# A two-layer attention and expert kernel: attention stacks read a round later, two causal stacks, and own orders for the first and last rounds

## What was changed

The reads of the first attention's stack (fw, fr, fs) and f_val get a stage "stack" one round behind "pre". All later stages move back by one round. The causal stack's read (qkr) gets a stage "cstack" right before "core", and there are two causal stacks instead of three; the values keep three buffers. The DRAM copies of the terms are doubled, so that a write waits only for the read of two items before. x_in has four buffers; z_f, xz, x_ct and x_sq have three; z_n has two. ScalarE's queue issues the loads of the weights at its start, where SyncE did so after its first round. The tile's row is loaded once and kept for its store. There are four orders: for the rounds before the first causal scores, for the rest of layer 1, for layer 2, and for the rounds from 64 on.

```diff
-RING = 3
+RING = 2
+V_RING = 3
-LAG = {"load": -1, "pre": 0, "first": 1, "pro": 2, "core": 4, "post": 5, "sort": 6, "tile": None, "fetch": None}
+LAG = {"load": -1, "pre": 0, "stack": 1, "first": 2, "pro": 3, "cstack": 4, "core": 5, "post": 6, "sort": 7, "tile": None, "fetch": None}
-        ("pre", "f_mom f_rstd f_norm f_nat f_val f_xz xc xc_cp sqx hs sh f_h f_r f_m f_l fw fr fs bzt bt"),
+        ("pre", "f_mom f_rstd f_norm f_nat f_xz xc xc_cp sqx hs sh f_h f_r f_m f_l bzt bt"),
+        ("stack", "fw fr fs f_val"),
+        ("cstack", "qkr"),
-        ("pro", "p_mom p_rstd p_norm zt lat l_mom l_rstd l_norm q rq lt k rk v qk_s qk_h qk_r qk_m qk_l qkw qkr"),
+        ("pro", "p_mom p_rstd p_norm zt lat l_mom l_rstd l_norm q rq lt k rk v qk_s qk_h qk_r qk_m qk_l qkw"),
...
+ORDER_START = {
+    "pe": "tu0 f0 tt0 cq0 f1 td0 cpv1 f2 tu1 cq1 lg zt td1 f3 cq2 rank cot1 tu2 y cq3 lat cnt cq4 xc cq5 f4 q ck0 at "
+          "cot0 f5 ck1 cpv0 mt lt fpv0 ck2 bt f6 tt1 k f7 tt2 fot0 v td2 ck3 fpv1 ck4 hs fot1 bzt ck5 xt",
...
+    "sp": "xload ts0 gl tl0 keep ts1 tl1 ts2 fw tl2 md fr fs qkr park",
 ORDER_A = {
-    "pe": "cq0 tt0 tt1 cpv1 f0 f1 tu0 cq1 zt cq2 xc lat f2 td0 f3 cq3 tu1 q cq4 f4 fpv0 rank lt tt2 cq5 bzt f5 k mt "
-          "cnt f6 f7 td1 cot1 fot0 hs at ck0 y ck1 tu2 ck2 v bt fpv1 xt ck3 lg ck4 cpv0 ck5 fot1 cot0 td2",
+    "pe": "cq0 f0 tt0 cpv1 f1 tu0 zt cq1 cq2 xc tt1 lat f2 td0 f3 cq3 tu1 q cq4 lt cq5 tt2 td1 rank f4 cnt tu2 cot1 "
+          "mt f5 fpv0 k at ck0 f6 y hs ck1 td2 ck2 bzt fot0 v f7 ck3 xt cpv0 lg ck4 fpv1 ck5 fot1 bt cot0",
-    "sp": "xload ts0 tl0 gl md ts1 keep park fw tl1 fr fs ts2 qkr tl2",
+    "sp": "fw xload fr fs ts0 md tl0 ts1 tl1 gl ts2 qkr tl2 park keep",
 ORDER_B = {
-    "pe": "cq0 cq1 cq2 tt0 bs cpv1 zt cq3 lat bpt cq4 tt1 tu0 cq5 lt cot1 rank at q mt y tu1 cnt td0 k ck0 v ck1 tt2 "
-          "ck2 td1 bra xt ck3 tu2 lg cpv0 bzt td2 cot0 ck4 bt ck5",
+    "pe": "cq0 cq1 tt0 cpv1 bs cq2 cot1 zt cq3 lat cq4 tu0 cq5 bpt tt1 lt at rank q mt k tu1 y td0 cnt ck0 ck1 v td1 "
+          "ck2 xt tt2 bra ck3 ck4 tu2 lg cpv0 bzt td2 cot0 ck5 bt",
-    "sp": "gl xload md keep ts0 park tl0 ts1 tl1 ts2 tl2 qkr",
+    "sp": "xload md qkr gl ts0 keep tl0 ts1 park tl1 ts2 tl2",
+ORDER_END = {
...
+def phase(r):
+    if r < LAG["core"]:
+        return 0
+    if r - LAG["first"] < B:
+        return 1
+    return 2 if r < N else 3
...
                 elif name == "fw":
                     sp.wait_ge(f_low, n + 1)
-                    if n:
-                        sp.wait_ge(f_stacked[(n - 1) % 2], F_READS * ((n - 1) // 2 + 1))
-                    write(sp, terms_f, F_SLOTS, lambda x: f_parts[x][:], f_written)
+                    if n >= 2:
+                        sp.wait_ge(f_stacked[n % 2], F_READS * (n // 2))
+                    write(sp, terms_f[n % 2], F_SLOTS, lambda x: f_parts[x][:], f_written)
...
                 elif name == "qkr":
                     sp.wait_ge(qk_written, C_WRITES * (n + 1))
                     if n >= RING:
                         sp.wait_ge(scores_k, 6 * (n - RING + 1))
-                    read(c_stack[:, n % RING, :, :, :], terms_c, C_FIRST, qk_stacked[n % RING])
+                    read(c_stack[:, n % RING, :, :, :], terms_c[n % 2], C_FIRST, qk_stacked[n % RING])
...
-                if first:
-                    first = False
-                    for dst, src in LOADS:
-                        sp.dma_start(dst, src).then_inc(weights_loaded, 16)
...
         def _(act):
-            act.wait_ge(ones_set, 1 + RING)
+            for dst, src in LOADS:
+                act.dma_start(dst, src).then_inc(weights_loaded, 16)
+            act.wait_ge(ones_set, 1 + V_RING)
```

More of the change, by code:

```diff
@@ L86 @@
 BAND_ONLY = set("f_xz bzt bt bs bmax bexp bpt bra".split())
-ORDER_A = {
[6 rows of a table removed]
-    "pool": "p_rstd f_rstd l_rstd gy scat qk_s acc y_rms csel0 csel1 csel2 f_nat csel3 csel4 f_xz xmid csel5 f_val",
-    "sp": "xload ts0 tl0 gl md ts1 keep park fw tl1 fr fs ts2 qkr tl2",
+ORDER_START = {
[6 rows of a table added]
+    "pool": "csel0 p_rstd f_rstd csel1 f_nat gy f_xz csel2 csel3 y_rms l_rstd acc csel4 scat qk_s csel5 f_val xmid",
+    "sp": "xload ts0 gl tl0 keep ts1 tl1 ts2 fw tl2 md fr fs qkr park",
+}
+ORDER_A = {
[6 rows of a table added]
+    "pool": "p_rstd f_rstd f_nat f_xz l_rstd gy qk_s csel0 y_rms csel1 csel2 scat acc csel3 csel4 xmid csel5 f_val",
+    "sp": "fw xload fr fs ts0 md tl0 ts1 tl1 gl ts2 qkr tl2 park keep",
 }
 ORDER_B = {
[5 rows of a table removed]
-    "pool": "p_rstd f_rstd l_rstd gy acc scat y_rms csel0 qk_s csel1 csel2 f_xz xmid csel3 csel4 csel5",
-    "sp": "gl xload md keep ts0 park tl0 ts1 tl1 ts2 tl2 qkr",
-}
[5 rows of a table added]
+    "pool": "p_rstd f_rstd l_rstd gy qk_s y_rms csel0 acc f_xz csel1 csel2 xmid csel3 csel4 csel5 scat",
+    "sp": "xload md qkr gl ts0 keep tl0 ts1 park tl1 ts2 tl2",
+}
+ORDER_END = {
[5 rows of a table added]
+    "pool": "f_xz p_rstd l_rstd gy y_rms qk_s csel0 csel1 acc csel2 csel3 xmid scat csel4 csel5 f_rstd",
+    "sp": "md qkr ts0 xload tl0 ts1 tl1 ts2 gl tl2 park keep",
+}
+ORDERS = (ORDER_START, ORDER_A, ORDER_B, ORDER_END)
+def phase(r):
[4 more added lines that the diff above has]
+    return 2 if r < N else 3
 TABLE_ROUND = {last + LAG["sort"]: g for g, last in enumerate(LAST_OF)}
@@ L145, in steps @@
 def steps(engine, r):
-    order = ORDER_A if r - LAG["first"] < B else ORDER_B
-    for name in order[engine].split():
+    for name in ORDERS[phase(r)][engine].split():
         n = index(name, r)
@@ L216, in build @@
         ident = const("ident")
-        x_in = sb("x_in", [P, 3, TC, D])
+        x_in = sb("x_in", [P, 4, TC, D])
         stats, mv = sb("stats", [P, TC, 6]), sb("mv", [P, TC, 2])
         f_ve, f_rstd = sb("f_ve", [P, TC]), sb("f_rstd", [P, 2, TC])
[L221 to L224, removed]
+        z_f = sb("z_f", [P, 3, TC, D])
+        z_n = sb("z_n", [P, 2, TC, D])
+        xz = sb("xz", [P, 3, TC, D])
+        x_ct, x_sq, x_rest = sb("x_ct", [P, 3, T]), sb("x_sq", [P, 3, T]), sb("x_rest", [P, T])
         z_bt, t_t = x_ct, x_sq
@@ L283, in build @@
         x_mid_d = nc.dram_tensor("layer_1_out", (B, T, D), F32).ap()
-        terms_f, terms_c = (nc.dram_tensor(f"terms_{x}", (n, P, T), BF16).ap() for x, n in (("f", TERMS + 1), ("c", 2 * TERMS)))
+        terms_f, terms_c = ([nc.dram_tensor(f"terms_{x}_{i}", (n, P, T), BF16).ap() for i in range(2)]
+                            for x, n in (("f", TERMS + 1), ("c", 2 * TERMS)))
         rows_d = [nc.dram_tensor(f"rows_by_expert_{i}", (ROWS, D), F32).ap() for i in range(3)]
@@ L292, in build @@
         consts_loaded, weights_loaded, minus_loaded = sem("consts_loaded"), sem("weights_loaded"), sem("key_rows_loaded")
-        x_loaded, left = [sem(f"x_loaded_{i}") for i in range(2)], [sem(f"acc_out_left_{i}") for i in range(2)]
+        x_loaded, left = [sem(f"x_loaded_{i}") for i in range(4)], [sem(f"acc_out_left_{i}") for i in range(2)]
         f_var, f_rstd_done, f_normed, f_natural = sem("f_var"), sem("f_rstd_done"), sem("f_normed"), sem("f_natural")
@@ L399, in step @@
                 if name == "xload":
-                    if n >= 3:
-                        sp.wait_ge(x_mid_done, n - 2)
+                    if n >= 4:
+                        sp.wait_ge(x_mid_done, n - 3)
                     if n >= B:
@@ L415, in step @@
                         sp.wait_ge(scores_f, 2 * G * (n - 1))
-                    read(f_stack[:, n % 2, :, :, :], terms_f, F_FIRST, f_stacked[n % 2])
+                    read(f_stack[:, n % 2, :, :, :], terms_f[n % 2], F_FIRST, f_stacked[n % 2])
                 elif name == "fs":
@@ L468, in _ @@
                 shift_rows(dst, minus_b[:], minus_loaded)
-            first = True
+            tile_at = {}
             for r in ROUNDS:
@@ L496, in _ @@
                         "p g (v r) -> p g v r", r=QUAD)[:, :, :, HD:HD + 1], 1.0).then_inc(ones_set, 1)
-            pool.wait_ge(ones_set, 1 + RING)
+            pool.wait_ge(ones_set, 1 + V_RING)
             zero = pool.to_reg(0.0)
@@ L509, in step @@
                     pool.wait_ge(f_rstd_done, n + 1)
-                    if n:
-                        pool.wait_ge(values_f_done, n)
+                    if n >= 2:
+                        pool.wait_ge(values_f_done, n - 1)
                     for c in range(TC):
-                        last = nc.gpsimd.tensor_scalar(z_n[:, c, :], x_in[:, n % 3, c, :], mv[:, c, 0:1], f_rstd[:, n % 2, c:c + 1],
+                        last = nc.gpsimd.tensor_scalar(z_n[:, n % 2, c, :], x_in[:, n % 4, c, :], mv[:, c, 0:1], f_rstd[:, n % 2, c:c + 1],
                                                        ALU.subtract, ALU.mult)
@@ L529, in step @@
                         pool.wait_ge(att_f_done, 2 * n + 2)
-                        before = x_in[:, n % 3, :, :]
+                        before = x_in[:, n % 4, :, :]
                     else:
@@ L533, in step @@
```

(50 more changed lines are left out.)

16 lines of the change are left out of this document (8 added, 8 removed), and 23 rows, old and new, of tables (ORDER_A, ORDER_B, ORDER_END, ORDER_START).

## The computation

```python
x = x + attn_a(layernorm(x))   # per head (16 heads of 8): softmax(xc @ xc.T) @ x, xc centred over the tokens
x = x + ffn(layernorm(x))
x = x + attn_b(layernorm(x))   # softmax of x W x.T in a band of 64, repr + relu(probs @ repr)
x = x + ffn(layernorm(x))

def ffn(x):                    # causal attention with a latent of 64, then 4 experts of 512, top 1
    z = rmsnorm(x, norm1_w)
    q = rope(z @ Wq.T); lat = layernorm(z @ Wdkv.T)
    k, v = rope(lat @ Wuk.T), lat @ Wuv.T
    x = x + softmax(causal(q @ k.T / sqrt(8))) @ v @ Wo.T
    z = rmsnorm(x, norm2_w)
    e = argmax(z @ gate_w.T + gate_b)
    return x + relu(z @ W1[e] + b1[e]) @ W2[e] + b2[e]
```

## The kernel as it stood

| | |
|---|---|
| median of three runs | 2353.51 us |
| profiled execution, its own time | 2345.58 us |
| its span | 2343.9 us |
| TensorE matmul busy | 1875.4 us (80%) |
| VectorE busy | 1593.8 us (68%) |
| ScalarE busy | 1197.5 us (51%) |
| GpSimd busy | 1142.7 us (49%) |
| mean granted clock of TensorE | 0.914 of full speed |
| busy TensorE, 0 to 60 us | 18.49 us |
| busy TensorE, 60 to 120 us | 32.06 us |
| busy TensorE, 600 to 1200 us | 513.99 us |
| busy TensorE, 2260 to 2344 us | 34.28 us |

### Its profile

One profiled execution on the slowest core, in us unless ns is written; L12 is line 12 of the kernel. 1 busy time (PEld: TensorE's weight loads), 2 busy tenths in 40 slices (PEclk: granted clock), 3 DMA queues, 4 the chain that ended last, 5 costly groups with the idle time before them and its releaser, 6 DMA issues.

```text
span 2343.9 us, 56206 instructions
## 1 busy us (share of the span) xinstructions
PE 1875.4 (80%) x19328; PEld 1272.3 (54%) x19360; DVE 1593.8 (68%) x4837; ACT 1197.5 (51%) x2385; POOL 1142.7 (49%) x1296
## 2 busy tenths in 40 slices
PE   2587779888888888888888888888888888887653
PEld 1244446555555555555566666666565666565542
DVE  2367777767767677777787877777877777775300
ACT  1455456565655656566555555555555545453321
POOL 2233443444545455455455655555555555554412
PEclk9788888999999999999999999999999999998766
DMA  4224445455555455555545554555554544554343
GB/s 132 96 70 140 147 151 184 145 183 158 160 156 153 144 157 150 169 154 148 150 145 152 149 147 144 149 151 146 148 153 143 155 141 137 145 156 147 106 125 100
DMA packets 320056, 339.05 MB, mean 145 GB/s; under 512 B 29584, under 2 KB 269472, under 8 KB 319776
## 3 DMA queue, kind: packets, MB, share of 16 engines
q1 hardware_dynamic: 192800, 268.32, 37.0%
q10 hardware_dynamic: 104448, 50.36, 7.3%
q0 software_dynamic: 22528, 16.79, 4.1%
HBM read 218.65 MB, written 115.87 MB: 143 GB/s over the span
## 4 chain that ended last, share of the span: by engine, by line
PE 48%; DMA 15%; DVE 12%; SPq 11%; ACT 6%; issue 5%; POOL 2%; ACTq 1%; POOLq 0%; DVEq 0%
PE side L956 27%; PE pair L956 14%; DVE maxima L851 6%; DMA f_stack<-shift_f 5%; PE side L967 5%; DMA c_stack<-max_t 4%; SPq L389 3%; ACT probs_c L684 3%; DMA w_tile<-in_experts 3%; DVE xm L870 2%; SPq L377 2%; SPq L396 2%; DMA terms_c<-qk_part_l 2%; ACT probs_f L609 1%; ACTq L377 1%
## 5 line engine op out<-in xcount | busy, mean ns | idle before, releaser
L851 DVE TENSOR_REDUCE maxima<-pair 128x4 f32<-128x1024 f32 (+1 forms) x384 | 463.1, 1218 | 156.6 <-PE pair L956 155.4
L684 ACT ACTIVATE probs_c<-pair 128x1024 f32<-128x1024 f32 x384 | 385.1, 1030 | 148.9 <-PE pair L956 147.6
L556 POOL TENSOR_SCALAR_AFFINE_SELECT probs_c<-probs_c 128x512 f32<-128x512 f32 (+1 forms) x384 | 302.0, 797 | 180.2 <-ACT probs_c L684 180.0
L609 ACT ACTIVATE probs_f<-pair 128x1024 f32<-128x1024 f32 x256 | 254.3, 1021 | 251.9 <-PE pair L956 250.0
L956 PE MATMUL pair<-c_stack 48*128 48x256 bf16 (+3 forms) x4096 | 322.5, 252 | 59.6 <-DMA c_stack<-max_t 48.2
L711 ACT ACTIVATE hidden<-side,w_tile 128x128 f32<-128x128 f32 x704 | 200.6, 370 | 179.2 <-PE side L956 179.2
L587 POOL DMA_INDIRECT whole<-y_by_expert,place x128 | 205.5, 1605 | 113.5 <-DMA y_by_expert<-y_tile 48.8
L956 PEld LDWEIGHTS pair<-c_stack 48*128 48x128 bf16 (+1 forms) x4096 | 164.3, 97 | 168.2 <-DMA c_stack<-max_t 63.8
L956 PE MATMUL side<-probs_c,values_c 128*32 128x256 f32 (+1 forms) x4096 | 212.6, 352 | 30.0 <-POOL probs_c L556 30.0
L956 PE MATMUL pair<-qmask_b,halves_b 64*128 64x256 bf16 (+1 forms) x1536 | 184.4, 320 | 50.3 <-ACT probs_c L684 19.0
L956 PE MATMUL side<-x_tile_t,w_tile 128*128 128x128 f32 x1408 | 217.4, 303 | 8.9 <-ACT x_tile_t L705 8.9
(11 more groups left out here) (162 smaller groups left out, 3496.6 us busy)
## 6 DMA issues: line engine op xcount, KB each, us to landing
w_tile<-in_experts SPq DMA_DIRECT2D x176, 578.0 KB
c_stack<-terms_c SPq DMA_DIRECT2D x256, 192.0 KB
f_stack<-terms_f SPq DMA_DIRECT2D x128, 192.0 KB
terms_c<-qk_part_h ACTq DMA_DIRECT2D x128, 192.0 KB
terms_c<-qk_part_m ACTq DMA_DIRECT2D x128, 128.0 KB
x_tile<-rows_by_expert SPq DMA_DIRECT2D x176, 64.0 KB
y_by_expert<-y_tile SPq DMA_DIRECT2D x176, 64.0 KB, 1.8
terms_c<-qk_part_l ACTq DMA_DIRECT2D x128, 64.0 KB
```

The costliest lines, as they stand in the source:

```text
L556: nc.gpsimd.affine_select(block_, block_, [[0, V if part < 2 else 2 * V], [1, P]], ALU.is_ge, zero, base=0, channel_multiplier=-1).then_in ...
L609: nc.scalar.activation(probs_f[:, slot, :, 2 * j:2 * j + 2, :].rearrange("p c i q -> p i c q"), pair(name, n)[:].rearrange("p i (c q) -> p ...
L684: nc.scalar.activation(dst.rearrange("p (j i) q -> p i j q", i=2), pair(name, n)[:].rearrange("p i (j q) -> p i j q", q=w), ACT.Exp).then_ ...
L851: nc.vector.reduce_max(maxima[:, c, :].rearrange("p (i j) -> p i j", i=2)[:, :, j:j + nj], ps[:].rearrange("p i (j k) -> p i j k", j=nj), ...
```

## On the chip

The edit saved 5.7% of the run time.

The kernel takes 2225.14 us (median of 4 runs, 2224.38 to 2225.49), against 2358.51 us for the kernel before in four runs on the same chip (2349.48 to 2373.53). The ratio is 0.9428, with a 95% interval of 0.9375 to 0.9481: faster by 5.7%, some 133 us, where 58 us and at most 109 us were forecast.

What follows compares the result with a forecast made beforehand. The prediction took TensorE to set the pace, with idle time as a sum of waits. Its terms, -18 (start), -33 (layer 1), -5 (layer 2) and -2 (last rounds, weights), sum to -58 us, giving 2295 us, range 2245 to 2340 us.

Steps and rivals of the forecast that it cites:

- TensorE sets the pace, and its idle time is the sum of its waits: Whole kernel: TensorE is busy for 80% of the span; its idle time is the sum of many waits.
- With its stack read a round ahead, TensorE's wait for the first attention's stack should nearly vanish: Transfers and issue run under a round of other work; the wait is 40.9 us over 21 rounds between 240 and 1200 us.
- Layer 1 gains 33 of the 40.9 us: Steady part of layer 1: about 33 us credited, as other waits stand close behind, such as 26.9 us for wt_f.
- its way to a slower kernel: Causal read starts late behind SyncE's queue: 3 us late in 64 rounds costs about 192 us; slower by over 1%: 0.09.
- The start gains 18 us: Pipeline fill: three waits sum to 34 us, against one more round; -18 us net, own order included.
- The price of the extra round: Pipeline fill: one more round without its wait, 28.56 - 11.38, costs some 17 us.
- Layer 2 gains 5 us because only its order changes: Layer 2 lacks the first attention's stack; only the new order touches waits of 36.4 and 31.2 us for maxima: -5 us.
- The last rounds and the weights gain 2 us: Last rounds' own order and the weights on ScalarE's queue: about -2 us together.

## Afterwards

### Why the prediction was wrong

**The main cause.** The kernel became faster by 133 us (2358.51 to 2225.14), and the largest part, 67.3 of the 120.9 us between the profiled spans, lies in layer 2, which the prediction credited with 5 us. About half of it comes from the causal stack's read. Before, SyncE issued it at a round's end, in some rounds a few us ahead of the transfer of the shifted maxima, the last rows that TensorE needs for its next scores. With that read alone issued a round later, behind the maxima, in the kernel before, the wait for them fell from 36.4 to 6.2 us, and the layer's stretch (items 29 to 63) from 1008.8 to 974.3 us. A third comes from the engines' orders: with them put back in the changed kernel, the stretch grew from 941.5 to 964.6 us. The remaining 10 us or so are not assigned, and are hardly more than the 8 us by which traces differ; most of them lie in the last two rounds of the stretch, which took 59.1 us before, 54.1 us with the read alone moved and 45.5 us after the change. Elsewhere the start brought 34 us up to item 7 and the end 26.3 us, while the middle of layer 1 gained nothing.

**TensorE sets the pace, and its idle time is the sum of its waits.** Right in kind: 105.7 of the 120.9 us are idle time that went. But the sum had no term for the clock. In layer 2 TensorE's busy time for the same work fell from 854.6 to 830.8 us as its granted clock went from 0.95 to 0.99. The Trainium skill, TensorE: Matmul & The Clock Gate, section "What's actually happening", says that the array runs at 2.4 GHz while warm and at 1.2 GHz while cold; the trace agrees, as eight matmuls of one shape took 1.16 us in one round and 2.04 us in another.

**With its stack read a round ahead, TensorE's wait for the first attention's stack should nearly vanish.** Right: 40.9 us between 240 and 1200 us before, none after.

**Layer 1 gains 33 of the 40.9 us.** This step failed. The stretch between items 7 and 28 took 770.4 us before and 771.3 us after. The prediction looked for the next wait among those of the old trace and took that for wt_f, a VectorE result (26.9 us). The one that came was new: between 240 and 1200 us TensorE waited 76.3 us for the causal stack's terms, because their read is now issued in the round before its use, behind tile stores and loads on SyncE's queue. With that read moved right behind the maxima, layer 1's stretch fell to 708.1 us and the kernel to 2158.19 us. The prediction named this very mechanism as its way to a slower kernel, a causal read that starts late and lands 3 us late in each of 64 rounds. It did come, at 3.3 us for each of the 21 items between 7 and 28 (69.1 us), and not in layer 2, whose order issues the read early. It belonged in the sum for layer 1, not in the tail. The cause named with it, the two stacks, does not hold: moved in the order, the read is issued 0.1 us behind the maxima. The stretch lost 63 us to it, as the granted clock too was 0.91 with it and 0.96 without.

**The start gains 18 us.** Right in mechanism, too small. The first maxima came 23.5 us earlier and item 7 gained another 10.5 us, 34 us in all. The price of the extra round, some 17 us, was right (rounds of 17.5 and 17.0 us in place of 27 to 29 us), but part of it is the own order for the first rounds, which the prediction did not size. It is worth 9.4 us by itself: with layer 1's order in its place the rounds took 20.9 and 20.5 us, and the first maxima came at 116.6 instead of 107.2 us. The read a round ahead was not undone by itself; that it brought the other 14 us is argued from these rounds. The 10.5 us between items 0 and 7 stay without an assigned cause: with layer 1's order in the first rounds the stretch took 230.5 us against 228.9 us.

**Layer 2 gains 5 us because only its order changes.** This step failed most: the gain there is 67.3 us. The diff also changes when layer 2's causal read is issued, and the 36.4 us of waits for two transfers of 4 KB were a sign that something stood ahead of them. TensorE's waits for the shifted maxima fell from 36.4 to 4.1 us, those for the maxima from 31.2 to 12.5 us. And 23.9 of the 67.3 us are busy time, which the sum left out.

**The last rounds and the weights gain 2 us.** For the weights right: with them back on SyncE's queue the kernel takes 2228.35 us, the same. For the end wrong: 164.6 us became 138.3. The end's own order explains 3.5 us, and loading a tile's row once 5.8 us. Some 17 us have no run of their own. They go with TensorE's wait for the experts' weights, which fell from 37.0 to 13.5 us in this stretch, and to 14.2 us with layer 2's order in the end. In the order before, the store of an item's output, which waits for GpSimd's gather (24.2 us in the end before, 12.8 us after), stood ahead of the tiles' stores and loads on SyncE's queue; in the new orders a tile's store goes ahead of it. That this is the cause is argued and not shown.

**What was passed over.** The single load of the tile's row had no term at all. With the row of each expert tile loaded twice, the changed kernel takes 2252.64 us, so this small edit is worth 27 us, 17.5 of them in the middle of layer 1, where it brings the late causal read forward (TensorE waits 69.1 us for it, and 94.9 us with the row loaded twice).

Whether two causal stacks instead of three cost anything elsewhere was not tried by itself.

### What to carry to other kernels

- When a long read and a short, urgent transfer share a queue, issue the short one first and the long one right behind it. A wait of some us for a few KB points to what was issued ahead of it.
- A read moved to the round before its use must also move to the front of its queue's order; when a change shortens one wait, go through the new issue order for the transfer that now has the least slack.
- On a queue that issues in order, even the reads of registers count: every one ahead of a late transfer delays it.

### What the runs showed of the hardware

- Two transfers of 4 KB had landed at most 1.2 us after their issue when the last of 1 MB of reads had been issued 5.4 us ahead of them, and only 3.6 us after it when that was 2.7 us.
- TensorE at 0.91 of its clock in one order and 0.96 in another, for the same matmuls in layer 1, without more work: 670.78 against 644.50 us busy. The waits for a transfer came together with the lower level, but with those for the shifted maxima taken away in layer 2 (36.4 to 6.2 us) the clock moved only from 0.95 to 0.96.
- A register read ahead of a store took the issuing queue some 0.7 us (0.77 us between a load's issue and the store's with it, 0.10 us without), and removing up to three of them per round brought 27 us in a kernel where a late transfer stood behind them.
- Which queue issues thirteen loads of weights made no difference (2228.35 against 2225.14 us). The Trainium skill, DMA: Bandwidth & Descriptors, section "Issuing engines are not separate DMA queues", says that transfers of all issuing engines run on the same DMA engines and that another issuer saves only the time of issue; the trace agrees: with ScalarE issuing them in the first 9 us, when it had nothing else to do, the first scores start 3.7 us earlier, and the time stayed the same.
